# Three products of a graph-attention layer in split float32r, its leaky ReLU as Parametric ReLU on ScalarE, finer stages in a new order

## The diff under test

The operands of `gx`, `hT` and `wh3` (x2, the probabilities p2, the hidden rows hT, the weights W_heads and W_out) are each split into a float32r high part, made by ScalarE, and a float32r low part, made by VectorE (p2, hT of `gx`) or GpSimd (x2, weights, hT of the heads). Each f32 product becomes three float32r products (low by high, high by low, high by high). The leaky ReLU becomes one Parametric ReLU of ScalarE, and VectorE keeps the row minimum alone; W0 and W_out have 258 columns instead of 259. W0 is loaded whole into a tile of its own and copied by ScalarE, and the two adjacency loads go from SyncE's to ScalarE's queue. The folding of W_heads and W_out is cut into four stages each, four matmuls of zeros run ahead of TensorE's first stage, and the order of all stages is a new one.

```diff
--- before.py
+++ after.py
...
+        wh_0.0 wh_1.0 wc.0 g0a.0 wh_0.1 wh_1.1 pt0.0 g0a.1 av0.0 wh_0.2 wh_1.2 wh_0.3 wh_1.3 pt0.1 g0a.2 g0a.3 x1T.0 av0.1 q.0
+        pt0.2 pt0.3 k.0 av0.2 x1T.1 av0.3 v.0 q.1 k.1 v.1 s0.0 x1T.2 s0.1 q.2 k.2 x1T.3 v.2 p0.0 p1.0 q.3 s0.2 s1.0 p0.1 p1.1
+        k.3 s1.1 v.3 p0.2 p1.2 s0.3 p2.0 p3.0 s1.2 p2.1 o.0 p3.1 p0.3 wo.0 p1.3 o.1 s1.3 p2.2 wo.1 x2T.0 p3.2 er.0 o.2 g2a0.0
+        g2a1.0 x2T.1 p2.3 p3.3 er.1 wo.2 o.3 g2d0.0 g2d1.0 g2a0.1 g2a1.1 gx0.0 wo.3 x2T.2 gx1.0 er.2 g2d0.1 hT0.0 hT1.0 g2a0.2
+        g2d1.1 hT2.0 x2T.3 hT3.0 er.3 gx0.1 g2a1.2 g2a0.3 g2a1.3 gx1.1 wh3_0.0 wh3_1.0 hT0.1 g2d0.2 hT1.1 g2d0.3 g2d1.2 g2d1.3
+        hT2.1 gx0.2 gx0.3 gx1.2 g3a.0 hT3.1 hT0.2 hT1.2 gx1.3 hT2.2 hT3.2 hT0.3 pt3.0 hT1.3 wh3_0.1 wh3_1.1 hT2.3 av3.0 hT3.3
+        wh3_0.2 wh3_1.2 g3a.1 o3T.0 g3a.2 wh3_0.3 pt3.1 pt3.2 f1.0 av3.1 av3.2 f2.0 wh3_1.3 o3T.1 o3T.2 g3a.3 f1.1 f1.2 pt3.3
+        f2.1 av3.3 x3T.0 f2.2 mj.0 o3T.3 mi.0 f1.3 am.0 x3T.1 f2.3 mj.1 mi.1 x3T.2 am.1 mj.2 mi.2 x3T.3 am.2 mj.3 mi.3 am.3""",
     "DVE": """
...
+        def parts(name, shape):
+
+            with nc.sbuf_tensor("raw_" + name, shape, F32) as raw:
+                pass
+            lo = sb(name + "_lo", shape, F32R)
+            return raw, sb(name + "_hi", shape, F32R), lo
...
+                g.m2, g.p2 = at(i, 2, "m2", [P, G, H2, P]), (at(i, 12, "p2_hi", [P, G, H2 * P], F32R), at(i, 10, "p2_lo", [P, G, H2 * P], F32R))
+                g.hT = at(i, 2, "hT_hi", [P, H2, C, G * P], F32R), at(i, 6, "hT_lo", [P, H2, C, G * P], F32R)
                 g.he = at(i, 0, "he", [P, 2, C * G * P])
-
-                g.wh3, g.m3, g.p3 = at(i, 12, "wh3", [P, G, D + 3]), at(i, 6, "m3", half), at(i, 6.5, "p3", half)
+                g.x2 = at(i, 0, "x2_hi", flat, F32R), at(i, 1, "x2_lo", flat, F32R)
...
-            sp.dma_start(adj_i, adj).then_inc(S["adj_in"], 16)
-            sp.dma_start(adjt_i, adj_t).then_inc(S["adj_in"], 16)
+            sp.dma_start(att0[:].rearrange("p k d -> p (k d)"), att_rows[:, 0:2 * D]).then_inc(S["att0_in"], 16)
...
+            def Wh_low(h):
+                def fn(g):
+                    pool.wait_ge(S["Wh_hi"], h + 1)
+                    pool.wait_ge(S["Wa_p"], h + 1)
+                    nc.gpsimd.tensor_tensor(WH[1][:, h], raw_Wh[:, h], f(WH[0][:, h]), ALU.subtract).then_inc(S["Wh_lo"], 1)
...
+            def h_low(h):
+                def fn(g):
+                    pool.wait_ge(S["h_hi"], g.act(f"hh{h}"))
+                    nc.gpsimd.tensor_tensor(g.hT[1][:, h], g.he[:, h % 2].rearrange("p (c n) -> p c n", c=C), f(g.hT[0][:, h]),
+                                            ALU.subtract).then_inc(S["h_lo"], 1)
+                return fn
...
+            def x2_low(g):
+                pool.wait_ge(S["x2_hi"], g.all)
+                nc.gpsimd.tensor_tensor(g.x2[1][:], g.x2n[:], f(g.x2[0][:]), ALU.subtract).then_inc(S["x2_lo"], 1)
...
-            act.dma_start(W0[:, :, 0:D], weight("W0", C * D).rearrange("p (c d) -> p c d", c=C)).then_inc(S["W0_in"], 16)
-            act.dma_start(att0[:].rearrange("p k d -> p (k d)"), att_rows[:, 0:2 * D]).then_inc(S["att0_in"], 16)
+            act.dma_start(W0_in[:].rearrange("p c d -> p (c d)"), weight("W0", C * D)).then_inc(S["W0_in"], 16)
+            act.dma_start(adj_i, adj).then_inc(S["adj_in"], 16)
+            act.dma_start(adjt_i, adj_t).then_inc(S["adj_in"], 16)
...
+            def leaky(dst, src, slope, **kw):
+
+                return copy(dst, src, ACT.Prelu, scale=slope, alpha=1.0 / slope, **kw)
...
+            def Wh_high(h):
+                def fn(g):
+                    act.wait_ge(S["Wh_in"], 16)
+                    copy(WH[0][:, h], raw_Wh[:, h]).then_inc(S["Wh_hi"], 1)
+                return fn
...
-                    made = copy(g.m0[:, b], g.bank(0, node(b)), scale=SLOPE0, bias=g.wh[:, b, D + 2:D + 3])
+                    made = leaky(g.m0[:, b], g.bank(0, node(b)), SLOPE0, bias=g.wh[:, b, D + 1:D + 2])
...
-                    copy(g.m2[:, b].rearrange("p h n -> p (h n)"), g.bank(b), scale=SLOPE2).then_inc(S["g2_m"], 1)
+                    leaky(g.m2[:, b].rearrange("p h n -> p (h n)"), g.bank(b), SLOPE2).then_inc(S["g2_m"], 1)
...
-                    act.wait_ge(S["g_ps"], g.pe(f"gx{b}", C, 1))
-                    copy(g.hT[:, :, 0, node(b)], g.bank(0).rearrange("p (h n) -> p h n", h=H2)).then_inc(S["g"], 1)
+                    for c in range(C):
+                        act.wait_ge(S["g_ps"], g.pe(f"gx{b}", C, c + 1))
+                        copy(g.hT[0][:, :, c, node(b)], g.bank(c).rearrange("p (h n) -> p h n", h=H2)).then_inc(S["g"], 1)
...
+            def h_high(h):
+                def fn(g):
+                    act.wait_ge(S["h_f"], g.dve(f"hT{h}"))
+                    copy(g.hT[0][:, h].rearrange("p c n -> p (c n)"), g.he[:, h % 2]).then_inc(S["h_hi"], 1)
+                return fn
...
-                V.tensor_tensor(m, m, z, ALU.min).then_inc(S[n + "_l"], 1)
-                dve.wait_ge(S[n + "_l"], count)
                 V.tensor_reduce(small(0), m, AX, ALU.min).then_inc(S[n + "_top"], 1)
-
-            def least_one(g, n, z, m, sources, small):
-
-                dve.wait_ge(S[n + "_m"], g.all)
-                for b in range(G):
-                    made = V.scalar_tensor_tensor(m[:, b], z[:, b], sources[:, b], m[:, b], ALU.add, ALU.min)
-                made.then_inc(S[n + "_l"], 1)
-                dve.wait_ge(S[n + "_l"], g.all)
-                V.tensor_reduce(small(0), m[:], AX, ALU.min).then_inc(S[n + "_top"], 1)
...
+            def g2d(b):
+                def fn(g):
+                    dve.wait_ge(S["p2"], g.act(f"g2d{b}"))
+                    V.tensor_tensor(g.p2[1][:, b], g.bank(b), f(g.p2[0][:, b]), ALU.subtract).then_inc(S["p2_lo"], 1)
+                return fn
...
-                    dve.wait_ge(S["g_ps"], g.pe(f"gx{b}", C, C))
-                    V.tensor_copy(g.hT[:, :, 1, node(b)], g.bank(1).rearrange("p (h n) -> p h n", h=H2)).then_inc(S["g1"], 1)
+                    for c in range(C):
+                        dve.wait_ge(S["g"], g.act(f"gx{b}", C, c + 1))
+                        V.tensor_tensor(g.hT[1][:, :, c, node(b)], g.bank(c).rearrange("p (h n) -> p h n", h=H2),
+                                        f(g.hT[0][:, :, c, node(b)]), ALU.subtract).then_inc(S["g1"], 1)
...
-                    V.scalar_tensor_tensor(g.hT[:, h].rearrange("p c n -> p (c n)"), g.he[:, h % 2], -1.0, g.bank(h % 2), ALU.add, ALU.max).then_inc(S["h_f"], 1)
+                    V.scalar_tensor_tensor(g.he[:, h % 2], g.he[:, h % 2], -1.0, g.bank(h % 2), ALU.add, ALU.max).then_inc(S["h_f"], 1)
...
+            def three(dst, a, b, start=True, stop=True):
+
+                T_.matmul(dst, a[1], b[0], start=start, stop=False)
+                T_.matmul(dst, a[0], b[1], start=False, stop=False)
+                return T_.matmul(dst, a[0], b[0], start=False, stop=stop)
...
-                        T_.matmul(g.bank(c), g.x2n[:, b, c * P:(c + 1) * P], g.p2[:, b], start=True, stop=True).then_inc(S["g_ps"], 1)
+                            pe.wait_ge(S["g1"], g.dve("gx0", C, c + 1))
+                        of = (slice(None), b, slice(c * P, (c + 1) * P))
+                        three(g.bank(c), (g.x2[0][of], g.x2[1][of]), (g.p2[0][:, b], g.p2[1][:, b])).then_inc(S["g_ps"], 1)
...
-                        made = transposed(g, h % 2, t, WH[:, h], g.hT[:, h])
+                        for c in range(C):
+                            of = (slice(None), h, c)
+                            w = of + (slice(t * P, (t + 1) * P),)
+                            made = three(g.bank(h % 2, slice(t * G * P, (t + 1) * G * P)), (WH[0][w], WH[1][w]),
+                                         (g.hT[0][of], g.hT[1][of]), c == 0, c == C - 1)
...
-                    pe.wait_ge(S["h_f"], g.dve("hT3"))
+                        pe.wait_ge(S["Wout_lo"], H2)
+                    pe.wait_ge(S["h_lo"], g.pool("hh3"))
                     for k in range(H2 * C):
-                        made = T_.matmul(g.bank(b, slice(0, D + 3)), g.hT[:, k // C, k % C, node(b)], WOUT[:, k], start=k == 0, stop=k == H2 * C - 1)
+                        of = (slice(None), k // C, k % C, node(b))
+                        made = three(g.bank(b, slice(0, D + 2)), (g.hT[0][of], g.hT[1][of]), (WOUT[0][:, k], WOUT[1][:, k]), k == 0,
+                                     k == H2 * C - 1)
...
+            pe.wait_ge(S["Wa_z"], 1)
+            for _ in range(WARM):
+                T_.matmul(ps[:, 2 * NG - 1, 0:D], WA[:, 0], WA[:].rearrange("p c n -> p (c n)"), start=True, stop=True)
...
```

More of the change, by code:

```diff
@@ L49 @@
-    "DVE": """
[L50 to L58, removed]
@@ L153, in __init__ @@
                 g.oT, g.x2n = at(i, 0, "oT", halves), at(i, 14, "x2n", flat)
-                g.x2T, g.ee, g.xb = at(i, 5, "x2T", halves), at(i, 6, "ee", [P, G * P], F32R), at(i, 7, "xb", flat)
-                g.m2, g.p2 = at(i, 2, "m2", [P, G, H2, P]), at(i, 12, "p2", [P, G, H2 * P])
```

(128 more changed lines are left out.)

96 lines of the change are left out of this document (54 added, 42 removed).

## What the kernel has to compute

```python
def _L0_gnn_ref(x, adj, W, a_src, a_dst):
    Wh = x @ W
    logits = (Wh @ a_src)[:, :, None] + (Wh @ a_dst)[:, None, :]
    logits = jnp.where(logits >= 0, logits, 0.2 * logits)
    ...
    return softmax(logits) @ Wh

def _gat_heads(x, adj, W, a):            # layer 2: 4 heads, then 1 head
    Wh = jnp.einsum('bnf,hfo->bhno', x, W)
    f1 = jnp.einsum('bhno,ho->bhn', Wh, a[:, :O])
    f2 = jnp.einsum('bhno,ho->bhn', Wh, a[:, O:])
    e = f1[:, :, :, None] + f2[:, :, None, :]
    e = jnp.where(e > 0, e, 0.01 * e)
    e = jnp.where(adj[None, None] > 0, e, -1e9)
    return jnp.einsum('bhnm,bhmo->bhno', jax.nn.softmax(e, axis=-1), Wh)

def _L2_gnn_ref(x, adj, W_heads, a_heads, W_out, a_out, ...):
    h = jax.nn.elu(_gat_heads(x, adj, W_heads, a_heads))     # x @ W_heads: (256, 4 x 256)
    h = jnp.transpose(h, (0, 2, 1, 3)).reshape(B, N, -1)
    out = jax.nn.elu(_gat_heads(h, adj, W_out[None], a_out[None])[:, 0])
    y = jnp.maximum(out @ w1 + b1, 0.0) @ w2 + b2 + out
    return layernorm(y) * ln_gamma + ln_beta

x = _layernorm(x + _L0_gnn_ref(x, ...)); x = _layernorm(x + _L1_gnn_ref(x, ...))
x = _layernorm(x + _L2_gnn_ref(x, ...)); x = _layernorm(x + _L3_gnn_ref(x, ...))
```

## Baseline

| | |
|---|---|
| time, median of 3 runs | 229.72 us (228.56 to 229.73) |
| the profiled execution's own time | 228.66 us |
| its span on the slowest core | 226.9 us |
| cores | 222.9 to 226.9 us |
| TensorE (PE) busy | 207.1 us, 91% |
| VectorE (DVE) busy | 142.8 us, 63% |
| ScalarE (ACT) busy | 113.4 us, 50% |
| GpSimd (POOL) busy | 59.4 us, 26% |
| chain that ended last | PE 76%, DVE 16%, DMA 3%, ACT 2% |

### One profiled run, no edit

The page is one execution under the profiler, slowest core; times in us unless marked ns, Lnnn a source line. Parts: engine busy times, 40 slices in busy tenths (PEclk is TensorE's granted clock), DMA queues, the critical chain, the costliest instruction groups (busy, mean ns, idle before and its releaser), DMA issues.

```text
span 226.9 us, 3421 instructions; the slowest of 8 cores (222.9 to 226.9 us)
## 1 busy us (share of the span) xinstructions
PE 207.1 (91%) x1192; PEld 166.9 (74%) x1192; DVE 142.8 (63%) x413; ACT 113.4 (50%) x374; POOL 59.4 (26%) x91
## 2 busy tenths in 40 slices
PE   0798999778989999999999999999999999999980
PEld 0476878556868867888868886888858887788860
DVE  0446899699985884387226551477035794676974
ACT  2126462756436968698245575497537524332110
POOL 8000430355135336414401031001200141211331
PEclk9999999889999999999999999999999999999997
DMA  5899950000000000000000000000000000000112
GB/s 115 267 331 313 326 222 3 0 3 0 0 3 3 0 4 0 0 3 0 0 0 3 0 0 0 3 1 1 0 0 3 0 0 0 0 3 0 46 46 94
DMA packets 5521, 10.18 MB, mean 45 GB/s; under 512 B 512, under 2 KB 4096, under 8 KB 4992
## 3 DMA queue, kind: packets, MB, share of 16 engines
q1 hardware_dynamic: 4944, 9.44, 12.6%
q10 hardware_dynamic: 560, 0.53, 1.2%
HBM read 8.92 MB, written 1.05 MB: 44 GB/s over the span
## 4 chain that ended last, share of the span: by engine, by line
PE 76%; DVE 16%; DMA 3%; ACT 2%; issue 1%; POOLq 0%; ACTq 0%; DVEq 0%; POOL 0%
PE ps L804 17%; PE ps L791 15%; PE ps L978 12%; PE ps L955 6%; DVE scrap L512 6%; DMA att<-in_att_rows 3%; PE ps L886 3%; PE ps L896 3%; PE ps L786 2%; PE ps L945 2%; PE ps L995 2%; PE ps L849 2%; PE ps L1037 2%; PE ps L925 2%; PE ps L937 1%
## 5 line engine op out<-in xcount | busy, mean ns | idle before, releaser
L804 PE MATMUL ps<-hT,wh_w 128*128 128x256 f32 x128 | 29.5, 381 | 0.0
L978 PE MATMUL ps<-wout,hT 128*128 128x259 f32 x128 | 28.8, 382 | 0.0
L978 PEld LDWEIGHTS ps<-wout,hT 128*128 128x128 f32 x128 | 24.1, 190 | 3.7
L312 POOL TENSOR_TENSOR n_ve<-n_mv,eps_t 128x2 f32<-128x2 f32 x20 | 4.4, 221 | 83.6 <-DVE n_mv L604 83.6
L804 PEld LDWEIGHTS ps<-hT,wh_w 128*128 128x128 f32 x128 | 23.8, 190 | 3.3 <-issue 0.2
L342 ACT ACTIVATE m<-m,top 128x128 f32<-128x128 f32 x48 | 18.6, 392 | 4.3 <-DVE top L595 3.9
L321 POOL TENSOR_TENSOR m<-m,top 128x512 f32<-128x512 f32 x8 | 8.3, 1039 | 43.1 <-DVE top L692 43.1
L791 PE MATMUL ps<-w,xt 128*128 128x259 f32 (+2 forms) x40 | 12.3, 457 | 7.3 <-DMA w<-in_weights 6.8
L704 DVE SCALAR_TENSOR_TENSOR hT<-he,ps 128x512 f32<-128x512 f32 x16 | 11.0, 685 | 9.1 <-ACT he L337 8.8
L791 PEld LDWEIGHTS ps<-w,xt 128*128 128x128 f32 x40 | 9.4, 265 | 9.4 <-DMA w<-in_weights 6.7
L804 PE MATMUL ps<-x1T,wqkvo 128*128 128x256 f32 x64 | 15.1, 384 | 0.6 <-ACT x1T L337 0.6
(11 more groups left out here) (151 smaller groups left out, 452.1 us busy)
## 6 DMA issues: line engine op xcount, KB each, us to landing
xt<-in_x_t SPq DMA_DIRECT2D x4, 256.0 KB, 10.2
xn<-in_x_n SPq DMA_DIRECT2D x4, 256.0 KB, 11.7
wqkvo<-in_weights SPq DMA_DIRECT2D x1, 1024.0 KB, 12.5
wout<-in_weights SPq DMA_DIRECT2D x1, 1024.0 KB, 11.2
wh_w<-in_weights SPq DMA_DIRECT2D x1, 1024.0 KB, 12.5
att_h<-in_att_rows SPq DMA_DIRECT2D x1, 1024.0 KB, 14.4
wffn<-in_weights SPq DMA_DIRECT2D x1, 1024.0 KB, 16.4
out_x<-xo SPq DMA_DIRECT2D x4, 256.0 KB, 2.2
```

Of the source, the lines that this page charges most:

```text
L804: made = T_.matmul(g.bank(bank, slice(t * G * P, (t + 1) * G * P)), w[:, c, t * P:(t + 1) * P], xT[:, c], start=c == 0, stop=c == C - 1)
L978: made = T_.matmul(g.bank(b, slice(0, D + 3)), g.hT[:, k // C, k % C, node(b)], WOUT[:, k], start=k == 0, stop=k == H2 * C - 1)
```

## Measured

Run time went down by 4.3%.

The changed kernel took 219.93 us (median of 4 runs, 217.23 to 220.42) against 229.39 for the kernel before; the ratio is 0.957, 95% interval 0.948 to 0.965, so it is 4.3% faster. The profiled execution took 220.42 us, its cores 211.6 to 218.7.

The account below looks back on a forecast made before the run. The prediction took TensorE to bound the kernel. From 229.7 us it took off 17 for cheaper products and 1.5 at the start and added 3.5 for splitting, giving 214.7 us, range 207 to 224.

Parts of the forecast that it names:

- TensorE bounds the kernel, so a shorter stream is a shorter run: From 60 to 180 us TensorE is busy 119.3 of 120 us, so shortening its stream there shortens the run.
- A float32r product of 256 columns takes 0.11 us if its weight load hides, one of 512 takes 0.22; 17 us saved: hT and wh3 products fall from 27.7 and 28.1 us to 21.1 each, gx from 14.1 to 10.6; 17 us saved.
- If the load does not hide, the gain is gone: 235 us: A 256-column float32r product takes 0.155 us, three 0.47 against 0.43; 235 us; chance of slower by over 0.5%: 0.09.
- An earlier load of W0 and four warming products at the start give 1.5 us: At the start, eight passes take 3.78 us after waiting 6.75 for W0, where 1.7 would do; 1.5 us gained.
- The splitting costs 3.5 us at the seams: Seams and first pair: ScalarE copy (0.6 us) and GpSimd subtraction (1.04) per head stage, uncovered by interleaved pairs; 3.5 us.

## Review

### Why the prediction was right, and which of its terms were not

The forecast was 214.7 us in a range of 207 to 224; measured were 219.93, and 219.38 in a second set of runs, against 229.4 and 229.0 before. Direction and range held, the gain was 9.5 us and not 14.7. **The main cause of the gain is that three float32r products take TensorE less time than the two passes of one f32 product**: with one f32 product in place of the three and everything else left, the kernel took 232.58 us, 13.2 us more than the changed kernel.

- *TensorE bounds the kernel, so a shorter stream is a shorter run.* Right. Between 100 and 180 us TensorE stayed busy 79.9 of 80 us on the core looked at, in the changed kernel and in the one with f32 products alike, and the 12.6 us that the products' starts account for came out as 13.2 us of time.
- *A float32r product of 256 columns takes 0.11 us if its weight load hides, one of 512 takes 0.22; 17 us saved.* The mechanism was right, the term was mis-sized: they start 0.120 and 0.23 us apart, so it was worth 12.6 us by the trace and 13.2 by the run. A hundredth of a microsecond on 384 products is 3.8 us. The slip was in the reading: the rows of the kernel before put 0.24 us between the ends of the 512-column float32r product and of the bf16 one ahead of it, and the forecast took 0.22, and half of that for 256 columns. With 0.24 and 0.12 the same sum gives 12.3 us, close to what was measured. The loads of these products start every 0.12 us, just as the products do. The Trainium skill, "TensorE: Matmul & The Clock Gate", section "LDWEIGHTS (loading the stationary operand)", puts a load at its columns over 1.2 per ns, an estimate of 107 ns for 128 columns. The trace agrees with it in so far as 0.107 us fits under the 0.120 us between two loads. Whether the load or the columns set the 0.120 us was not tried by a run; half of the 0.232 us of 512 columns is already 0.116.
- *If the load does not hide, the gain is gone: 235 us.* It did not happen; 0.120 us lies near 0.11 and far from 0.155.
- *An earlier load of W0 and four warming products at the start give 1.5 us.* Wrong, they gave nothing that reaches the later stages. On the slowest core the first real product started at 5.58 us, not 6.75, and the second pair's products began at 11.98 us, not 14.27. But the third pair's x had not landed: TensorE waited 3.38 us for it, and all eight cores of this execution waited for it, 0.8 us and more, where four of eight did before. The next 16 passes then took 5.41 us, partly at half clock, where 3.5 is usual. The first projection stage (the first product of `x1T` with the weights) began at 27.9 us on this core against 26.4 before; over the eight cores its mean start was 25.5 us (25.2 in a second execution) against 25.1. The warming products helped on five cores of eight: the first eight real passes, at least 3.60 us on every core before, took 2.0 to 2.5 us on five cores and 3.6 to 3.8 on three, the slowest among them. The time won was lost again in the wait for x.
- *The splitting costs 3.5 us at the seams.* Not found at the seams in this order of stages: with GpSimd's making of the heads' low parts cut from 20.4 to 3.5 us of work the time stayed at 219.7 us, and TensorE stood still 0.1 us between 100 and 180. In another order there is such a cost, and a larger one: with the old order and the small stages put in by hand the kernel took 266.25 us, TensorE waiting 15.4 us for those same low parts. The splitting may cost at another place, the low part of W_out, as the last rows of this section show.
- *What the forecast did not have: the clock.* With f32 products the rest of the change made the kernel 3.6 us slower than before (232.58 against 229.0). The cores' median granted clock fell from 0.992 to 0.967, in stretches of 3 to 10 us at 0.50, which is 1.2 GHz of 2.4, after TensorE had waited 1.1 to 3.9 us. The kernel before had such a stretch too, of some 3 us on three of the eight cores, after a wait of 1.5 us. With three of the waits filled by products of zeros the clock was back at 0.991 and the kernel took 216.45 us, so filling them won back 2.9 us (2.7 by the ratios) of the 3.6. The Trainium skill, "TensorE: Matmul & The Clock Gate", Part 1, describes a gate with these two rates that follows how busy TensorE has been. The traces agree: both rates are in them, and the lower one comes after waits and went where the waits were filled. The last 0.7 us were not traced by a run. On cores whose clock stayed at 0.99 or more the kernel with f32 products took 225.0 and 223.4 us, the kernel before 224.9 on average, and the changed kernel 211.6 on the one such core, so that at full clock the rest of the change neither won nor lost anything, as far as so few cores can show.

The account: the saving in products was forecast 3.8 us too large (17 against 13.2). All the rest was forecast as a loss of 2.0 us (3.5 for the splitting less 1.5 at the start) and measured as one of 3.6, by another cause, for the most part the clock. 214.7 + 3.8 + 1.6 = 220.1, from the 229.7 that the forecast started at. That the two sizes of the rest lie so near each other is luck: neither of its two terms was found.

Where the wait ahead of the long stretch at half clock comes from: before the first score stage TensorE waits 1.83 to 2.06 us for the keys, `kk`, which VectorE makes. In the kernel before VectorE made the first of them at 30.3 us (core 1), ahead of the products that fold the attention vectors into W_out. The new order puts three of the four stages of this folding ahead of them, and two of its products were held up. VectorE's timeline, one core of the changed kernel:

```profile
32.34 1.48 DVE L585 CUSTOM_DVE_ANT_0 scrap<-raw_wout,att_out 128x256 f32<-128x256 f32 x1
33.75 0.41 DVE L585 CUSTOM_DVE_ANT_0 scrap<-raw_wout,att_out 128x256 f32<-128x256 f32 x1
34.36 0.43 DVE L585 CUSTOM_DVE_ANT_0 scrap<-raw_wout,att_out 128x256 f32<-128x256 f32 x1 [0.19 <-DVE raw_Wouta L585]
34.71 1.49 DVE L585 CUSTOM_DVE_ANT_0 scrap<-raw_wout,att_out 128x256 f32<-128x256 f32 x1
...
39.01 0.84 DVE L720 TENSOR_SCALAR kk<-ps,colsb 128x256 f32<-128x256 f32 x2
```

GpSimd on the same core:

```profile
32.09 1.44 POOL L330 TENSOR_TENSOR xr<-xn,rowsb 128x512 f32<-128x512 f32 x1
34.38 1.54 POOL L315 TENSOR_TENSOR wout_lo<-raw_wout,wout_hi 128x512 fp32r<-128x512 f32 x1 [0.84 <-DVEq L659]
```

Each long product (1.48 us against 0.41) ends 0.3 us after the end of a GpSimd instruction that had begun before it, and together they are 2.1 us late, more than the 1.84 us that TensorE waits. The second of these GpSimd instructions makes the low part of W_out, so the splitting may have a share in the wait, and the new order another. This was read from the trace and not tried by a run.

### What to carry to other kernels

Price a cheaper product by the distance between starts, weight loads included: an error of 0.01 us on 384 products was 3.8 us against a gain of 13.2. Splitting f32 into three float32r products pays where TensorE bounds the kernel and the order of stages puts other work between the makers of the low parts and the product that reads them; an order that did not lost 37 us against the kernel before. After any change, read the granted clock of every core: a wait of 2 us was followed by up to 10 us at half clock on most cores, and ten products of zeros ahead of three waits bought 2.9 us back. Look at all cores before saying what a start does: the slowest one alone said that the warming products did nothing.

### What the runs showed of the hardware that was not expected

- A wait of 1.84 us sufficed on some cores to bring a stretch at half clock, and did not on others of the same run: of cores that waited for `kk` about equally, some stayed at 1.00, and which ones changed from one execution to the next. A later wait of 1.12 us was followed by half clock on two of eight cores. The time is that of the slowest core: the mean span was 215.1 us, the longest of each execution 217.7 on average.
- At the start of the stream eight f32 passes took 3.78 us, 0.47 each, where 0.22 is usual. The eight real passes after them took 3.6 to 3.8 us on three cores and 2.0 to 2.5 on five, although the clock's rows say 1.00 between 4 and 8 us on all of them.
- VectorE's product of two SBUF operands took 0.41 us alone and up to 1.5 us beside GpSimd's. The Trainium skill, "SBUF — State Buffer", section "SBUF: two separate sides", calls the port pair of the two engines an exclusive lock held for a whole instruction; the trace agrees with that.
- GpSimd's subtraction into a float32r tile took 1.29 us for 512 columns and its multiplication by a broadcast column 1.05, against the one price of 1.04 assumed for both.
